# Transposes of tile 0 on TensorE, and the second weight queued behind the first, in a macaron block

## What was changed

The rows of tile 0 are no longer turned by four DMA transposes: TensorE turns each block of 128 tokens into a free PSUM bank (eight transposes), and ScalarE copies the bank to `xT`. The second weight's four loads leave the GpSimd queue, where they waited for the third chunk of the first weight, and follow the first weight's loads on the SyncE queue. ScalarE normalises the rows before it sums any weight; the absolute sums are dealt out anew (ScalarE takes three chunks of the second weight and VectorE one; before it was two and two). The second total, its thresholds and the first ternary of the second weight come one step earlier on VectorE and two earlier on TensorE, the third quarter of the first weight two steps later, and the output products of tile 0 start at step 6 and not at step 8. The waits that counted the DMA transposes count one fewer.

```diff
--- before.py
+++ after.py
@@ -165,6 +165,7 @@
         S = [bank("S0"), bank("S1")]
 
         QB = S + H
+        X0 = [S[0], S[1], A[2], A[3]]
 
 
         s_x0 = [sem(f"x0_loaded{i}") for i in range(SUB)]
@@ -191,10 +192,13 @@
             {k: sem(f"{n}{k}") for k in "FAQ"} for n in
             ("ln_stat", "ln_aggr", "ln_pre", "ln_pow", "ln_r", "ln_v", "ln_hi", "ln_lo"))
         ln_mean = {k: sem(f"ln_mean{k}") for k in "FA"}
+        x0_turned, x0_saved = sem("x0_turned"), sem("x0_saved")
         xT_landed = [sem(f"xT_landed{i}") for i in range(SUB)]
         qT_landed = [sem(f"qT_landed{i}") for i in range(SUB)]
 
         def wait_turned(eng, landed, k):
+            if k <= 0:
+                return
             for i in range(SUB):
                 wait(eng, landed[i], 16 * k)
         h_ready, gelu_done, sq_done, hi_done, lo_done, proj_done = (
@@ -256,7 +260,7 @@
                     if c == 0:
                         sp.wait_ge(gram_ready, DC * TPB * (o + 1))
                     if c == 1:
-                        wait_turned(sp, xT_landed, TPB * (o + 1) + 2)
+                        wait_turned(sp, xT_landed, TPB * (o + 1) + 1)
                     if c >= 2:
                         sp.wait_ge(gu_saved, 2 * (DC * o + c - 1))
                         sp.wait_ge(mw_prod, 3 * (DC * o + c - 1))
@@ -272,8 +276,9 @@
                 sp.dma_start(X[:, i, :], x_v[:, i, :]).then_inc(s_x0[i], 16)
             for c in range(DC):
                 sp.dma_start(wf_st[:, c, :], wf_v[:, c, :]).then_inc(s_wf[c], 16)
-            for i in range(SUB):
-                turn_x(0, i)
+            for c in range(4):
+                sp.dma_start(wp_st[c // 2][:, 4 * (c % 2):4 * (c % 2) + 4, :],
+                             wp_v[:, 4 * c:4 * c + 4, :]).then_inc(s_wp[c], 16)
             for n in range(2 * NT):
                 if n == TPB + 1:
                     load_W(0)
@@ -361,10 +366,6 @@
                         nc.gpsimd.tensor_tensor(mu_sum[i], mu_sum[i], mu_term[i], ALU.add).then_inc(mw_ready, 1)
 
             rsqrt(pw, ve, ln_pre["F"], ln_pow["F"], 0)
-            pool.wait_ge(s_wf[2], 16)
-            for c in range(4):
-                pool.dma_start(wp_st[c // 2][:, 4 * (c % 2):4 * (c % 2) + 4, :],
-                               wp_v[:, 4 * c:4 * c + 4, :]).then_inc(s_wp[c], 16)
             pool.wait_ge(s_wp[3], 16)
             load_x(2)
             load_x(3)
@@ -385,7 +386,10 @@
             def fc(n, s):
                 i, j = sub_quarter(n, s)
                 wait(pe, gelu_done, STEPS * n + s - 1)
-                pe.wait_ge(xT_landed[i], 16 * (n + 1))
+                if n == 0:
+                    pe.wait_ge(x0_saved, i + 1)
+                else:
+                    pe.wait_ge(xT_landed[i], 16 * n)
                 for c in range(DC):
                     if n == 0:
                         pe.wait_ge(tern_f, c + 1 if j == 0 else DC + j)
@@ -455,7 +459,7 @@
                         hooks(s)
                     fc(n, s)
                     if n == 0:
-                        for k in range(max(0, 3 * (s - 8) // 2), max(0, 3 * (s - 7) // 2)):
+                        for k in range(max(0, 4 * (s - 6) // 3), max(0, 4 * (s - 5) // 3) if s < 15 else 12):
                             proj(0, k)
                     elif s >= LAG:
                         proj(n, s - LAG)
@@ -529,19 +533,30 @@
                     last.then_inc(s_row, 1)
 
 
+            def turn_x0(i):
+                pe.wait_ge(ln_lo["F"], i + 1)
+                ps = X0[i][:].bitcast(F16).rearrange("p (k t) -> p k t", k=2 * DC)
+                for h in range(2):
+                    for c in range(DC):
+                        last = nc.tensor.transpose(ps[:, DC * h + c, :], hl[:, h, i, c * P:(c + 1) * P], id16[:])
+                last.then_inc(x0_turned, 1)
+
             pe.wait_ge(const_ready, 7)
+            for i in range(3):
+                turn_x0(i)
             pe.wait_ge(abs_dve, 3)
             pe.wait_ge(abs_act, 2)
             nc.tensor.matmul(A[1][:, 0:5], ones32[:], absum[:, 0, :], start=True, stop=True
                              ).then_inc(total_ready, 1)
+            turn_x0(3)
 
             def first(b):
-                if b == 6:
-                    pe.wait_ge(abs_act, 4)
-                    pe.wait_ge(abs_dve, 5)
+                if b == 4:
+                    pe.wait_ge(abs_act, 5)
+                    pe.wait_ge(abs_dve, 4)
                     nc.tensor.matmul(A[0][:, 0:4], ones32[:], absum[:, 1, 0:4], start=True, stop=True
                                      ).then_inc(total_ready, 1)
-                if b == 8:
+                if b == 6:
                     pe.wait_ge(scal, 6)
                 if b == 15:
                     pe.wait_ge(tern_p, 4)
@@ -588,7 +603,9 @@
                 buf = ub if kind == "Q" or (kind == "F" and k == 0 and s >= 2) else vb
                 if kind == "F":
                     act.wait_ge(ln_r["F"], 4 * (k + 1))
-                    wait_turned(act, xT_landed, k)
+                    wait_turned(act, xT_landed, k - 1)
+                    if k == 1:
+                        act.wait_ge(x0_turned, SUB)
                     if s < 2:
                         wait(act, ln_lo["A"], SUB * min(k - 1, NT))
                         wait(act, ln_lo["F"], SUB * k)
@@ -677,17 +694,27 @@
                 abs_sum(wp_st[c // 2][:, 4 * (c % 2):4 * (c % 2) + 4, :], absum[:, 1, c:c + 1],
                         turned.rearrange("p (c d) -> p c d", d=D))
 
-            act.wait_ge(s_wf[1], 16)
-            abs_sum(wf_st[:, 1, :], absum[:, 0, 1:2])
             for i in range(SUB):
                 act.wait_ge(s_x0[i], 16)
                 ln_row("F", 0, 0, i, hl)
                 ln_high("F", 0, i, hl)
+            act.wait_ge(s_wf[2], 16)
+            abs_sum(wf_st[:, 2, :], absum[:, 0, 2:3])
             act.wait_ge(s_wf[3], 16)
             abs_sum(wf_st[:, 3, F // 2:F], absum[:, 0, 4:5], turned[:, 0:F // 2])
-            abs_sum_p(0)
-            abs_sum_p(1)
+            for i in range(SUB):
+                act.wait_ge(x0_turned, i + 1)
+                nc.scalar.activation(xT[:, 0, :, i * P:(i + 1) * P],
+                                     X0[i][:].bitcast(F16).rearrange("p (k t) -> p k t", k=2 * DC), ACT.Copy
+                                     ).then_inc(x0_saved, 1)
+            for c in range(2):
+                abs_sum_p(c)
             act.wait_ge(scal, 5)
+
+            def first(b):
+                if b == 0:
+                    abs_sum_p(2)
+
 
             def scaled(n, b):
 
@@ -706,7 +733,7 @@
                                          S[0][:].bitcast(F16).rearrange("p (h c t) -> p h c t", h=2, c=DC),
                                          ACT.Copy).then_inc(u_saved[0], 1)
 
-            tile(0, False, False, True)
+            tile(0, False, False, True, first)
             with nc.allow_non_contiguous_dma(reason="the bias, one element per partition"):
                 act.dma_start(bcol[:], b_v).then_inc(s_b, 16)
             tile(1, True, False, True)
@@ -985,14 +1012,13 @@
                 dve.wait_ge(s_x0[s], 16)
                 ln_stats("F", 0, s, s)
             ln_var("F", 0, 0)
+            ln_scale("F", 0, 0)
             abs_sum(0, 0, F, 0)
-            ln_scale("F", 0, 0)
-            abs_sum(2, 0, F, 2)
-            for i in range(2):
+            abs_sum(1, 0, F, 1)
+            for i in range(3):
                 ln_low("F", 0, i, hl)
             abs_sum(3, 0, F // 2, 3)
-            for i in range(2, SUB):
-                ln_low("F", 0, i, hl)
+            ln_low("F", 0, 3, hl)
 
             dve.wait_ge(total_ready, 1)
             MEAN = 1.0 / (D * F)
@@ -1022,11 +1048,11 @@
 
             def first(b):
 
-                if b < 2:
-                    abs_sum_p(2 + b)
-                if b in (1, 7):
-                    ternary_f((2 if b == 1 else 3) * D, D)
-                if b == 2:
+                if b == 0:
+                    abs_sum_p(3)
+                if b in (3, 7):
+                    ternary_f((2 if b == 3 else 3) * D, D)
+                if b == 1:
                     dve.wait_ge(total_ready, 2)
                     V.tensor_reduce(gam[:, 1:2], A[0][:, 0:4], AX.X, ALU.add).then_inc(scal, 1)
                     dve.wait_ge(scal, 6)
@@ -1036,8 +1062,8 @@
                                     ).then_inc(thr_p, 1)
                     V.scalar_tensor_tensor(cs[:], gam[:, 1:2], MEAN, cs[:], ALU.mult, ALU.mult).then_inc(thr_p, 1)
                     dve.wait_ge(thr_p, 3)
-                if b in (2, 5, 9, 11):
-                    ternary_p((2, 5, 9, 11).index(b))
+                if b in (1, 5, 9, 11):
+                    ternary_p((1, 5, 9, 11).index(b))
                 if b == 15:
                     dve.wait_ge(tsum_ready, 1)
                     V.tensor_copy(Tsum[:], S[1][:]).then_inc(tsum_saved, 1)
```

## The program it belongs to

```python
x = x + 0.5 * ffn(layernorm(x), w_fc, w_proj)      # x: 2 x 2048 x 512
x = x + attn(layernorm(x), W, b)
x = x + 0.5 * ffn(layernorm(x), w_fc, w_proj)

def ternarize_weights(w):
    gamma = jnp.mean(jnp.abs(w))
    return jnp.sign(jnp.round(w / (gamma + EPS))) * gamma
def bitlinear(x, w):      # in value: absmax_quant(layer_norm(x)) with ternary w
    xn = layer_norm(x)
    x_hat = xn + stop_gradient(absmax_quant(xn) - xn)
    w_hat = w + stop_gradient(ternarize_weights(w) - w)
    return einsum('bsd,od->bso', x_hat, w_hat)
def ffn(x, w_fc, w_proj):          # w_fc 2048 x 512, w_proj 512 x 2048
    return bitlinear(gelu(bitlinear(x, w_fc)), w_proj)
def attn(x, W, b):                 # W 512 x 1536
    q, k, v = split(x @ W + b, 3, axis=-1)
    kv = sum(k / norm(k, axis=1) * v, axis=1)
    return q / norm(q, axis=1) * kv
```

## Baseline

| | |
|---|---|
| median of 3 runs | 1144.54 us (1141.43 to 1146.87) |
| profiled execution, its own time | 1145.53 us |
| span of the profile | 1143.7 us |
| TensorE matmul busy | 1103.9 us, 97% |
| VectorE busy | 674.3 us, 59% |
| ScalarE busy | 717.6 us, 63% |
| chain that ended last | TensorE 91%, issue 3%, DMA 2% |
| HBM read, written | 25.17 MB, 8.39 MB |

### Profiler output for the unedited kernel

One profiled execution on the slowest core, in us unless ns is written; L12 is line 12 of the kernel. 1 busy time (PEld: TensorE's weight loads), 2 busy tenths in 40 slices (PEclk: granted clock), 3 DMA queues, 4 the chain that ended last, 5 costly groups with the idle time before them and its releaser, 6 DMA issues.

```text
span 1143.7 us, 16661 instructions
## 1 busy us (share of the span) xinstructions
PE 1103.9 (97%) x5548; PEld 524.1 (46%) x5548; DVE 674.3 (59%) x1496; ACT 717.6 (63%) x1596; POOL 93.9 (8%) x111
## 2 busy tenths in 40 slices
PE   0799999999999999999999999999999999999998
PEld 0344454545445545454454554444444444444443
DVE  6875667465557664647656675555645565544534
ACT  4655768677673476776765626584847657474764
POOL 2000200000004110000000040000000000000000
PEclk9999999999999899999999999999999999999999
DMA  9655664545454346464444724564657547573644
GB/s 329 130 104 112 157 127 85 117 87 99 94 111 130 66 89 123 74 111 93 83 85 82 148 84 90 94 135 93 129 97 132 106 95 138 94 136 66 121 96 98
DMA packets 383942, 126.96 MB, mean 111 GB/s; under 512 B 374384, under 2 KB 374384, under 8 KB 383344
## 3 DMA queue, kind: packets, MB, share of 16 engines
q1 hardware_dynamic: 378624, 112.25, 49.9%
q0 software_dynamic: 3680, 13.63, 3.9%
q10 hardware_dynamic: 1552, 0.01, 0.1%
HBM read 25.17 MB, written 8.39 MB: 29 GB/s over the span
## 4 chain that ended last, share of the span: by engine, by line
PE 91%; issue 3%; DMA 2%; POOL 1%; ACT 1%; DVE 1%; SPq 0%; ACTq 0%; POOLq 0%; DVEq 0%
PE H L393 39%; PE A L409 38%; PE S L448 7%; PE S L425 5%; POOL scratch L361 1%; PE H L515 1%; DMA X<-wfT 1%; PE S L432 1%; DMA scratch<-W 1%; ACT scratch L608 0%; DVE wf L967 0%; PE S L566 0%; PE S L549 0%; DMA xT<-scratch 0%; DVE SB L965 0%
## 5 line engine op out<-in xcount | busy, mean ns | idle before, releaser
L393 PE MATMUL H<-wf,xT 128*128 128x512 fp8e4 x2048 | 489.5, 383 | 15.4 <-DVE wf L967 9.7
L409 PE MATMUL A<-wp,scratch 128*128 128x512 fp8e4 x2048 | 482.2, 379 | 0.0
L815 DVE SCALAR_TENSOR_TENSOR scratch<-scratch,kap 128x512 f16<-128x512 f32 x256 | 191.8, 751 | 337.7 <-ACT scratch L630 336.5
L622 ACT ACTIVATE scratch<-H,hscale 128x512 f32<-128x512 f32 x256 | 175.0, 683 | 323.7 <-PE H L393 320.3
L393 PEld LDWEIGHTS H<-wf,xT 128*128 128x128 f16 x2048 | 201.0, 99 | 259.2 <-issue 12.6
L409 PEld LDWEIGHTS A<-wp,scratch 128*128 128x128 f16 x2048 | 200.5, 98 | 242.0 <-issue 1.6
L630 ACT ACTIVATE scratch<-scratch,kap 128x512 f16<-128x512 f32 x256 | 183.3, 716 | 4.8 <-DMA scratch<-scratch 0.5
L637 ACT ACTIVATE dump<-scratch 128x512 f32<-128x512 f32 x256 | 157.4, 615 | 0.0
L448 PE MATMUL S<-U,qT 128*128 128x512 f16 x384 | 88.1, 379 | 0.0
L808 DVE TENSOR_TENSOR scratch<-scratch 128x512 f16<-128x512 f32 x128 | 87.0, 682 | 1.6 <-ACT scratch L614 1.6
L614 ACT ACTIVATE scratch<-scratch 128x512 f16<-128x512 f32 x128 | 79.1, 618 | 0.3
(11 more groups left out here) (154 smaller groups left out, 577.2 us busy)
## 6 DMA issues: line engine op xcount, KB each, us to landing
out<-X SPq DMA_DIRECT2D x32, 256.0 KB, 2.5
X<-x POOLq DMA_DIRECT2D x14, 512.0 KB, 4.0
scratch<-W SPq DMA_DIRECT2D x8, 768.0 KB, 4.7
X<-wfT SPq DMA_DIRECT2D x4, 1024.0 KB, 9.5
scratch<-scratch SPq DMA_TRANSPOSE x256, 3.1
X<-wpT POOLq DMA_DIRECT2D x2, 1024.0 KB, 7.4
scratch<-wpT POOLq DMA_DIRECT2D x2, 1024.0 KB, 12.1
X<-WT POOLq DMA_DIRECT2D x4, 512.0 KB, 4.6
```

The source lines that it names most:

```text
L393: last = nc.tensor.matmul(H[s % 2][:], xT[:, n % 2, DC * h + c, i * P:(i + 1) * P], wf[:, c, j * D:(j + 1) * D], start=(c == 0 and h == 0) ...
L409: last = nc.tensor.matmul(A[i][:], GT[:, Q % T_RING, 4 * h + f, :], wp[:, 4 * j + f, :], start=(j == 0 and f == 0 and h == 0), stop=(j == ...
L622: nc.scalar.activation(gf[:, Q % G_RING, :], H[s % 2][:], ACT.Gelu, scale=hscale[:, 0:1], accum_out=g_sum[:, n % 2, i, j:j + 1]).then_inc( ...
L815: V.scalar_tensor_tensor(g[:, D:2 * D], gf[:, Q % G_RING, :], kap[:, 0:1], g[:, 0:D], ALU.mult, ALU.subtract).then_inc(lo_done, 1)
```

## A guess before measuring

The prediction took TensorE's unsettled start, decided by VectorE up to tile 0's ninth hidden product, as the bound. 7 us plus 3.5 us make 10.5 us: 1144.5 - 10.5 = 1134.0 us, range 1129.0 to 1140.5.

## On the chip

The kernel now needs 0.83% less time.

The changed kernel takes 1135.29 us (median, 1134.22 to 1135.50) against 1144.99 us beside it: a ratio of 0.9917, 95% interval 0.9892 to 0.9942; that is 9.7 us. Measured once more beside another experiment it took 1134.38 us against 1144.18, ratio 0.9909 (0.9891 to 0.9927), 9.8 us. The forecast was 1134.0 us.

A forecast was written before the change was run, and what follows sets the result against it.

The forecast's parts named there:

- The start: Tile 0's start: first total at about 19 instead of 20.86 us, first GELU near 27 instead of 34.20.
- VectorE: Tile 0: waits 2 to 4 us for the second total, ternarises by about 39.5 (second weight) and 44.5 us (first).
- What held the ninth product: Tile 0: VectorE decides; the ninth product starts at 44.5 instead of 51.60 us, after the first weight's third-quarter ternary.
- the 7 us: Tile 0: earlier start of the ninth hidden product, at 44.5 instead of 51.60 us.
- the 3.5 us: Tile 0: two output products now ahead of the ninth hidden product, 2 x 1.73 us.
- All of it should reach the end.: Behind the ninth product TensorE stays busy, so the whole 10.5 us should reach the end: 1134.0 us.
- The slower rival: Start: queued second weight shares bandwidth with the first; first total 8 us later, about 1151 us with cold stretches; slower 0.03.

## Afterwards

### Why the prediction was right, and where its sum was not

The prediction said that TensorE starts and stops up to the ninth hidden product of tile 0 and has no wait worth the name behind it; that this product would start 7 us earlier, at 44.5 and not at 51.60 us, with two output products of 3.5 us ahead of it; and that these 10.5 us reach the end: 1134.0 us. Measured were 1135.29 and 1134.38 us against 1144.99 and 1144.18, which is 9.7 and 9.8 us, and the ninth product started at 44.48 us.

The main cause of the gain is that two things which held tile 0 back went together. With the rows turned by TensorE and copied by ScalarE the first GELU runs at 26.50 and not at 34.20 us. With the second weight's sums and first ternary moved up on VectorE, this ternary ends at 37.5 and not at 49.97 us; the low half behind it, and the seventh GELU that needs this low half, no longer come late (40.62 and not 50.72 us), and the ninth hidden product no longer waits 2.90 us for that GELU. The point behind tile 1 that all kernels share (the first column sums of the attention's covariance) comes 12.4 us earlier. With the turning by DMA put back it came 5.8 us later than in the changed kernel (the time 3.5 us longer, 1138.80 us); with the old order of sums and ternaries put back also 5.8 us later (1139.74 us). The turning alone, in the kernel before, moved it by 5.2 us, and everything but the turning by 6.6 us.

Point by point:

- The start. Forecast were a first total near 19, copies done near 23 and a first GELU near 27 us. They came at 19.6 (before: 20.86), 22.6 and 26.50. Right. One reading beside it was wrong: 31.42 us is not the landing of the last DMA transpose in the kernel before but the end of SyncE's issuing of them. The first, issued at 17.04, landed 13.4 us later, just ahead of TensorE's start at 30.50; the last was issued at 30.1 and landed 5.4 us later or more.
- VectorE. It was to wait 2 to 4 us for the second total and to finish the two ternaries at 39.5 and 44.5 us. It waited 0.54 us and finished at 37.5 and 42.4. TensorE had the fourth product done and the total taken by 33.3 us, since the second GELU ended at 31.2 us and the product took 1.9 us; the size of the wait was off, not its mechanism.
- What held the ninth product. In the kernel before it was not its own piece of the first weight (ready at 45.2 us) but the GELU two steps back, behind the second weight's first ternary; the prediction says only that VectorE decides, which is so. For the changed kernel it named VectorE's ternary of the third quarter of the first weight. It was done at 42.4; the product started at 44.48 because two output products ran ahead of it on a TensorE that had no gap since 37.41 us. This is the step that was wrong in its reason: the 7 us and the 3.5 us were taken as independent, but the output products push the ninth hidden product back. With them starting at step 8 again the ninth product started at 42.80 and the kernel took 1136.41 us. They are worth 2.0 us at the shared point (1.1 us in the median, not clear of noise), and the rest of the change brings the ninth product forward by 8.8 us (51.60 to 42.80). So it was luck that 44.5 us came out: a VectorE forecast 2 us late and 3.5 us counted in full cancelled.
- The clock, not counted. In the kernel before, TensorE stood idle for 2.90 us ahead of the ninth product and then had a granted clock of 0.57 from 52 to 56 us, so that this product and the output product behind it took 2.89 and 2.41 us and not 1.73 each. The prediction speaks of cold stretches only on its slower side. The changed kernel has no idle time ahead of the ninth product and 1.00 there. These are the stretches, first of the kernel before, then of the changed one (busy time of PE, PEld, DVE, ACT, POOL, then the granted clock):

```profile
52.00:56.00 4.00, 4.00 (x12) 1.47 (x11) 3.96 (x3) 3.53 (x10) 0.00 (x0) 0.57 0.99 190
```

```profile
42.00:46.00 4.00, 4.00 (x20) 1.79 (x19) 3.96 (x5) 2.94 (x8) 0.00 (x0) 1.00 0.50 72
```

  That is 1.84 us more, 2.89 + 2.41 - 2 x 1.73, and 7.12 us (51.60 - 44.48) and 3.45 us (the two output products) and 1.84 us make 12.4 us, which is what the shared point shows. The Trainium skill, page "TensorE: Matmul & The Clock Gate", Part 1, has the array at half rate by default and after idle time; the trace agrees as far as it goes, 0.57 behind 2.90 us of idle.
- "All of it should reach the end." 10.0 of 12.4 us did, by the spans of the two profiles. This did not hold: behind the start there are waits and slow stretches that differ between the kernels. The two reductions that end the attention's covariance work, 48 small f32 products each, took 16.77 us in place of 14.64, with a granted clock that falls to 0.50 within them, and the last of four DMA transposes at about 500 us landed after 3.95 us in place of 3.15, which left TensorE waiting for 0.98 us in place of 0.18. Across eight profiles of the kernels compared these two terms explain the differences behind tile 1 to within 1.4 us. The forecast of the time was near because the uncounted 1.84 us and these 2.4 us nearly cancel, which is luck too. The reductions scatter between executions (14.87 us when the changed kernel ran again). The wait belongs to the change: 0.98 to 1.61 us in all six profiles with the turning on TensorE, 0.18 and 0.20 in the two with the turning by DMA. Why that transpose lands later is open. The turning alone made the kernel 1.8 us faster in the median of 10 runs (0.5 to 3.0) for 5.2 us at the shared point; the wait accounts for 1.4 us of the difference, and whether the reductions are longer on average was not settled.
- The slower rival, that the second weight's loads would hold the first weight's back. The first weight was not held back: VectorE read the last chunk of it at 16.94 us (17.54 before). Nor did they gain anything: with these loads back on the GpSimd queue the kernel took 1133.56 us, ratio 0.9906 (0.9890 to 0.9923).

### What to carry to other kernels

Before a tensor engine settles, take each thing ahead of the first full stretch (rows turned, weight pieces ready, products in hand) as a wait of its own: two that stand one behind the other must both be moved; here each alone brought about half (5.2 and 6.6 of 12.4 us). Work filled into an idle stretch is worth only the idle time that is left after the other parts of the change (2.0 of 3.5 us here). And compare kernels at a shared point near the change as well as at the end: the 1.8 us of the turning alone hid 5.2 us at its own place. A term that looks like scatter should be set beside what each kernel has in common: the wait of 1 to 1.6 us came with the turning on TensorE each time.

### What was not expected of the hardware

The granted clock in the rows doesn't show every slow stretch. In the kernel before, the single 512-column products of TensorE's first hidden products run 0.43 us apart, twice the 0.216 us (1.73 / 8) of later ones, in a stretch whose granted clock reads 1.00. One row of its weight loads, which repeats every 0.43 us, and the stretch:

```profile
32.61 0.15 PEld L393 LDWEIGHTS H<-wf,xT 128*128 128x128 f16 x1 [0.28 <-issue]
```

```profile
30.00:35.00 5.00, 4.50 (x11) 1.64 (x12) 0.49 (x1) 0.78 (x2) 1.42 (x2) 1.00 1.17 254
```

The changed kernel has the same pace in both of its profiles, and the same microsecond reads 1.00 in the first and 0.50 in the second:

```profile
28.00:29.00 1.00, 1.00 (x4) 0.36 (x3) 1.00 (x1) 1.00 (x4) 0.97 (x2) 1.00 0.00 0
```

```profile
28.00:29.00 1.00, 1.00 (x4) 0.39 (x3) 1.00 (x1) 1.00 (x4) 0.40 (x1) 0.50 0.00 0
```

So a 1.00 near the start of these profiles is no proof of full pace; the distance of the products is.

A DMA transpose of one 128-token block lands after 3.2 us in the median of the whole kernel before. The four of tile 0, issued while the second weight streamed in, took 5.4 to 13.4 us. The source line of these transposes, all of them, and then the same for 14 to 34 us (shortest, median and longest time of issuing in ns, first and last issue in us):

```profile
L239 SPq DMA_TRANSPOSE xT<-scratch x64: 1231/1282/8357, 17.0 to 1081.6; - x64
...
DMA to landing us min/median/max: 3.0/3.2/13.4
```

```profile
L239 SPq DMA_TRANSPOSE xT<-scratch x4: 1308/2288/8357, 17.0 to 30.1; - x4
...
DMA to landing us min/median/max: 5.4/9.3/13.4
```

The same 48 small f32 products took between 5.86 and 8.75 us over the eight profiles; in the two looked at closely the longer one had the earlier fall of the clock. The Trainium skill, "TensorE: Matmul & The Clock Gate", Part 1, says of the ramp at a kernel's start that it differs from run to run; here the slow stretch far behind the start does the same, with 8.33 and 6.12 us for one reduction in two executions of the changed kernel.
